# GpSimd makes 15 of 64 scan read-outs, late loads on the SP queue, and a program end in halves of experts

## The chip, the cores and the metric

The kernel runs on one core of one Trainium2 chip. The core has five engines with queues of their own: TensorE (PE; its weight loads are listed as PEld), VectorE (DVE), ScalarE (ACT), GpSimd (POOL) and SyncE (SP), which here only issues transfers. They are tied together by semaphores alone. The metric is the device time of one execution in microseconds (us). All data are random draws from a fixed seed.

## What is computed

A tower of two layers over 4 sequences of 512 tokens with 128 features (2048 tokens):

```python
h = W_emb.T[tokens] + W_pos
h = h + attention(layernorm(h))        # 8 heads, a bias per key column from the edges
h = h + gate * (layernorm(h) @ We[i] + be[i])   # i, gate: one of 16 experts for each sequence
h = h + mamba(layernorm(h))            # below
h = h + moe(layernorm(h))              # below
```

The two parts that the change touches:

```python
def mamba(x):                          # 256 inner channels, 16 states
    xi, z = split(x @ W_in);  xc = silu(conv4(xi) + conv_b)
    dtr, Bm, Cm = split(xc @ W_xproj); dt = softplus(dtr @ W_dt + b_dt); A = -exp(A_log)
    for t in range(512):               # for each sequence, channel d and state s
        s[d, n] = s[d, n] * exp(dt[t, d] * A[d, n]) + dt[t, d] * xc[t, d] * Bm[t, n]
        y[t, d] = sum_n s[d, n] * Cm[t, n]
    return layernorm((y + xc * D) * silu(z) @ W_out + x) * gamma + beta

def moe(x):                            # 16 experts, each takes its 128 best tokens
    probs = softmax(x @ gate_w);  scores, tok = top_k(probs.T, 128)
    y = (gelu(x[tok] @ w1 + b1) @ w2 + b2) * scores
    return scatter_add(tok, y) + gelu(x @ sw1 + sb1) @ sw2 + sb2
```

## The kernel before, in words

The program is written by hand engine by engine; the order on each engine is that of its function, and each wait names a semaphore and a count. Tokens lie in 16 tiles of 128.

**Scan stage.** 64 units u = (sequence, state), 16 to a sequence, each on 128 partitions and 2 x 512 columns (two halves of the channels). For a unit, ACT writes the decays exp(dt*A) to PSUM (`decay_of`, L781), POOL multiplies dt*x by the row of B (`drive_of`, L571), DVE scans (`scan_of`, L1109, into `state`) and makes the read-out, state times the row of C (`read_of`, L1119, into `read_out`). PE spreads the row of C over the partitions (`spread_c`, L1483, from a three-part bf16 copy `c_stack`) and adds the read-out into the sum y in PSUM with an identity (`add_y`, L1498). `drive`, `state` and `read_out` have four buffers each, decays and spread rows two. Rows of B come from DRAM in pairs, broadcast to all partitions (`rows_of`, on SP). After each sequence DVE multiplies y by silu(z) (`gate_y`). Within the stage DVE also finishes dt for the last two sequences (`dt_of`, L1086 and L1088). Ahead of unit 32, ACT issues the 17 loads of constants for the moe part.

**Search, base, one-hot.** After the last norms the threshold of each expert is found bit by bit on DVE, with one PE sum a step. The shared MLP runs beside it on PE and ACT (`shared`, L837). When all four sequences of it are done, POOL adds it to `h` (L597), and `out` is filled with that base. DVE then ranks the picked tokens and makes one-hot tiles (`hot_b`, `val_b`, `hot_a`, L1250 to L1259); PE counts with them in two halves of 8 experts (L1590), DVE takes the diagonal and spreads it, PE turns it (L1597), and DVE copies the token indices to `idx_t` (L1278).

**Experts.** POOL gathers the rows of expert e (L607) and, `AHEAD` = 5 experts later, scatters the result of an earlier one, adding in memory (L621, even experts to `out`, odd ones to `odd_d`); a scatter waits for the one two before it to land. PE transposes the rows and makes both products, the second with a one-row product that adds b2 (L1622); DVE adds b1 (L1285) and scales by the score (L1294, `routed`). At the very end `odd_d` is added to `out`.

Of the kernel before, what the change touches and what calls it, by code (L numbers as in the profile page):

```python
# [48 lines left out]
ROW_PAIRS = 4  # L49
ROUTE = D + E1  # L50
# [4 lines left out]
AHEAD = 5  # L55
# [66 lines left out]
BANK_USE = {piece: k for k, piece in enumerate(p for now in SLOTS for p in now if p[0] in BANK_USES)}  # L122


def tower_kernel(nc, ids, emb, pos, edges, wanted, absent, attrs, ebw, ident, identb, ones,
# [7 lines left out]
    with ctx:  # L133
# [6 lines left out]
        def dram(name, shape, dt=F32):  # L140
# [100 lines left out]
        dbl = dbl_mem[0:32].rearrange("p k n -> p (k n)")  # L241
# [9 lines left out]
        b_row = sb("b_row", [P, ROW_PAIRS, 2, N], F32, mam)  # L251
        mam.close()
# [20 lines left out]
        b2_sb = sb("b2_sb", [1, E1, D], F32, moe)  # L273
# [46 lines left out]
        b_d = dram("b_d", [DS, T])  # L320
# [24 lines left out]
        lane_in, ffn_in, mamba_in, moe_in, moe_w_in = (  # L345
            sem(n) for n in ("lane_in", "ffn_in", "mamba_in", "moe_in", "moe_w_in"))
# [14 lines left out]
        row_b_in = [sem(f"row_b_in{j}") for j in range(ROW_PAIRS)]  # L361
        c_full = sem("c_full")
# [4 lines left out]
        logits_full, shifted, exped, probs_done, probs_turned, prob_x_done = (  # L367
            sem(n) for n in ("logits_full", "shifted", "exped", "probs_done", "probs_turned", "prob_x_done"))
        route_out = sem("route_out")
        counted, summed, bit_step = sem("counted"), sem("summed"), sem("bit_step")  # L370
        thr_ready, thr_turned = sem("thr_ready"), sem("thr_turned")
# [9 lines left out]
        added = [sem("added_even"), sem("added_odd")]  # L381
        zeroed, shared_done, merged = sem("zeroed"), sem("shared_done"), sem("merged")
# [23 lines left out]
        def _(sp):  # L406
# [22 lines left out]
            sp.dma_start(lane_sb[:], lane).then_inc(lane_in, 16)  # L429
# [12 lines left out]
            def rows_of(k):  # L442

                b, n = 2 * k // DS, 2 * k % DS
                if k >= ROW_PAIRS:
                    sp.wait_ge(drive_full, 2 * (k - ROW_PAIRS) + 2)
                if n == 0:
                    sp.wait_ge(b_out[b], 16)
                sp.dma_start(b_row[:, k % ROW_PAIRS], b_d[n:n + 2, b * N:(b + 1) * N].partition_broadcast(P)
                             ).then_inc(row_b_in[k % ROW_PAIRS], 16)  # L450

            for b in range(B):
                sp.wait_ge(dbl_done, b + 1)
# [28 lines left out]
        def _(pool):  # L482
# [152 lines left out]
        def _(act):  # L635
# [101 lines left out]
            def projected(b):  # L737
                act.wait_ge(dbl_full, b + 1)
                nc.scalar.copy(dbl[:, b * N:(b + 1) * N], ps[0:32, b, :]).then_inc(dbl_done, 1)
# [62 lines left out]
            act.wait_ge(late_c_done, B - 2)  # L802
            for dst, src in ((gw_sb, gate_w), (same_sb, same_expert), (bits_sb, bit_values),
                             (before_sb, before), (onesb_sb, onesb), (start_sb, run_start), (ai_sb, a_iota),
                             (bi_sb, b_iota), (tile_sb, tile_of), (own_sb, own_expert), (own_a_sb, own_a),
                             (sw1_sb, sw1),
                             (sw2_sb, sw2), (sb1_sb, sb1), (sb2_sb, sb2), (b1_sb, b1), (b2_sb, b2)):
                act.dma_start(dst[:], src).then_inc(moe_in, 16)
# [910 lines left out]
```

## Time and profile before

| what | value |
|---|---|
| median of 3 runs | 713.28 us (709.84 to 713.65) |
| the profiled execution | 712.55 us, of which the span is 710.7 us |
| busy, share of the span | PE 66%, DVE 72%, ACT 38%, POOL 40% |
| scan stage, 306 to 541 | 235 us |
| experts, 641 to the end | 70 us |

The span goes from the first to the last instruction on the engines; the execution has 1.85 us around it. A busy share is an average over stages with different owners, so what an edit is worth is read in its stage. Times in the rows are counted from the span's start.

### The profile page before, as it was taken

The page shows a single profiled execution, that of the slowest core. Times are in us where ns is not written, and L with a number is a line of the kernel's source. Part 1 is how long each engine was busy: PE and PEld are TensorE (multiplying, and loading weights), DVE is VectorE, ACT ScalarE, POOL GpSimd, SP SyncE. Part 2 cuts the span into 40 slices and gives each one's busy share as a digit, 9 for nine tenths or more (in the row PEclk, how much of TensorE's full clock was granted, in tenths as well). Part 3 has the DMA queues.
Part 4 walks back from the last instruction along what each step waited for, and adds up shares of the span by engine and source line. Part 5 has one row for each costly group of instructions (what it writes and reads, how often), then busy time and mean ns, then how long its engine had stood idle before and what let it go on. Part 6 is the DMA issues. An engine that isn't in the chain of part 4 may idle for free. (4 is left out here: it accounts for less than half of the span.)

```text
span 710.7 us, 5910 instructions
## 1 busy us (share of the span) xinstructions
PE 468.9 (66%) x1812; PEld 227.6 (32%) x1819; DVE 512.3 (72%) x904; ACT 269.5 (38%) x407; POOL 285.0 (40%) x213
## 2 busy tenths in 40 slices
PE   0413579998987756946666666667767468727980
PEld 0301212233324433312222222222225345526870
DVE  2771787878713669699999989999997557782330
ACT  0220325655572143976433224343331624311320
POOL 5740000300002224278765565676732610015872
PEclk9955757999999588769998898999999569955995
DMA  7195601700000000714321242322004920021334
GB/s 198 41 119 56 89 19 54 92 2 1 2 2 13 3 15 1 125 59 90 89 76 53 68 134 79 89 73 76 30 0 175 359 65 0 1 59 34 44 40 70
DMA packets 35686, 46.04 MB, mean 65 GB/s; under 512 B 9337, under 2 KB 23938, under 8 KB 34498
## 3 DMA queue, kind: packets, MB, share of 16 engines
q1 hardware_dynamic: 28214, 37.60, 22.2%
q0 software_dynamic: 4432, 6.43, 5.8%
q10 hardware_dynamic: 3011, 1.65, 0.9%
q8 instruction: 14, 0.23, 0.1%
q14 instruction: 15, 0.12, 0.1%
HBM read 34.74 MB, written 5.52 MB: 57 GB/s over the span
## 5 line engine op out<-in xcount | busy, mean ns | idle before, releaser
L571 POOL TENSOR_TENSOR drive<-dtx,b_row 128x1024 f32<-128x1024 f32 x64 | 150.5, 2356 | 75.5 <-DVE state L1109 65.8
L1498 PE MATMUL ps<-read_out,id_f 128*128 128x512 f32 x256 | 132.6, 643 | 69.5 <-DVE read_out L1119 69.4
L1109 DVE TENSOR_TENSOR_SCAN state<-ps,drive 128x1024 f32<-128x1024 f32 x64 | 145.9, 2280 | 4.6 <-ACT ps L781 4.6
L781 ACT ACTIVATE ps<-dt,a_neg 128x511 f32<-128x511 f32 x128 | 82.9, 681 | 132.2 <-DVE state L1109 123.9
L1018 DVE TENSOR_REDUCE nmax<-ps 128x1 f32<-128x512 f32 x128 | 82.8, 687 | 33.2 <-PE ps L1354 31.8
L1498 PEld LDWEIGHTS ps<-read_out,id_f 128*128 128x128 f32 x256 | 46.9, 200 | 145.8 <-DVE read_out L1119 109.5
L715 ACT ACTIVATE probs_mem<-ps 128x1024 f32<-128x1024 f32 x64 | 62.8, 1026 | 43.8 <-PE ps L1372 42.9
L1119 DVE TENSOR_TENSOR read_out<-state,ps 128x1024 f32<-128x1024 f32 x64 | 76.3, 1194 | 0.4 <-PE ps L1483 0.2
L1354 PE MATMUL ps<-k_stack,q_stack 99*128 99x512 bf16 x128 | 56.4, 452 | 25.6 <-DVE nmax L1018 13.1
L499 POOL TENSOR_SCALAR vare<-mv 128x4 f32<-128x4 f32 x20 | 4.9, 247 | 99.0 <-DVE mv L876 98.5
L1372 PE MATMUL ps<-q_stack,k_stack 102*128 102x512 bf16 x128 | 41.3, 413 | 0.6 <-ACT probs_mem L715 0.5
L1354 PEld LDWEIGHTS ps<-k_stack,q_stack 99*128 99x128 bf16 x128 | 12.8, 101 | 75.1 <-DVE nmax L1018 56.6
L401 POOL DMA_DIRECT2D k_stack<-qk_part x6 | 3.3, 553 | 83.1 <-PE ps L1372 83.1
L1382 PE MATMUL ps<-probs_mem,v_aug 128*32 128x512 f32 x256 | 35.0, 623 | 0.8 <-ACT probs_mem L715 0.8
L1307 PE MATMUL ps<-id_f,xn 128*128 128x128 f32 x16 | 4.4, 432 | 35.5 <-DVE xn L883 35.5
L1483 PE MATMUL ps<-c_stack,pick_sb 128*128 128x512 bf16 x57 | 22.8, 400 | 7.0 <-DVE dtx L1077 6.5
L1285 DVE TENSOR_TENSOR pre<-ps,b_sb 128x512 f32<-128x512 f32 x16 | 11.1, 691 | 20.6 <-PE ps L1613 20.6
L607 POOL DMA_INDIRECT rows<-route_d,idx_t x16 | 15.7, 984 | 21.2 <-DVE idx_t L1278 16.6
L597 POOL TENSOR_TENSOR h<-h,shared 128x2048 f32<-128x2048 f32 x1 | 4.5, 4493 | 48.2 <-ACT shared L837 48.2
L503 POOL TENSOR_TENSOR rstd<-vare,minus_half 128x4 f32<-128x4 f32 x20 | 21.5, 1075 | 1.7
L1187 DVE TENSOR_SCALAR_CACHE_REDUCE hits_x<-prob_x,cand 128x256 f32<-128x256 f32 x45 | 19.2, 476 | 1.0 <-DVE cand L1200 0.5
L1613 PE MATMUL ps<-rowsT,w_sb 128*128 128x128 f32 x128 | 19.5, 303 | 0.0
(259 smaller groups left out, 791.6 us busy)
## 6 DMA issues: line engine op xcount, KB each, us to landing
b_row<-b_d SPq DMA_DIRECT2D x32, 512.0 KB, 4.8
w_sb<-w SPq DMA_DIRECT2D x8, 1024.0 KB, 13.0
k_stack<-qk_part SPq DMA_DIRECT2D x18, 128.0 KB, 5.2
q_stack<-qk_part SPq DMA_DIRECT2D x18, 128.0 KB, 6.0
probs_mem<-key_d SPq DMA_DIRECT2D x4, 512.0 KB, 6.9
odd_d<-zero_sb SPq DMA_DIRECT2D x1, 1024.0 KB, 5.2
route_d<-xn SPq DMA_DIRECT2D x1, 1024.0 KB, 5.3
out<-h SPq DMA_DIRECT2D x1, 1024.0 KB, 5.1
```

The source lines that it names most:

```text
L503: nc.gpsimd.tensor_tensor(rstd[:, tiles], vare[:, tiles], minus_half[:], ALU.pow).then_inc(ln_rstd, 1)
L571: nc.gpsimd.tensor_tensor(drive[:, u % 4, :].rearrange("p (k n) -> p k n", n=N), dtx[:, :, b * N:(b + 1) * N], b_row[:, u // 2 % ROW_PAIRS ...
L715: nc.scalar.activation(probs[:, g % 2, hh, 2 * j:2 * j + 2, :], ps[:, 2 + 2 * j:4 + 2 * j, :], ACT.Exp).then_inc(expo_read, 1)
L781: ins = nc.scalar.activation(ps[:, 2 * (u % 2) + half, 1:], dt[:, half, b * N + 1:(b + 1) * N], ACT.Exp, scale=a_neg[:, half, n:n + 1])
L1018: nc.vector.tensor_reduce(nmax[:, g % 2, hh * TB + j:hh * TB + j + 1], ps[:, n % 2, :], AX.X, ALU.max, negate=True).then_inc(scores_read, 1)
L1109: nc.vector.tensor_tensor_scan(state[:, u % 4, :], ps[:, 2 * (u % 2):2 * (u % 2) + 2, :].rearrange("p k n -> p (k n)"), drive[:, u % 4, :] ...
L1119: nc.vector.tensor_tensor(read_out[:, u % 4, :].rearrange("p (k n) -> p k n", n=N), state[:, u % 4, :].rearrange("p (k n) -> p k n", n=N), ...
L1354: mm(ps[:, n % 2, :], q_stack[0:ROWS_A, b % 3, hh, tile_cols(j)], k_stack[0:ROWS_A, b % 3, hh, :], start=True, stop=True).then_inc(scores_ ...
L1372: ins = mm(ps[:, 2 + t, :], k_stack[0:ROWS_B, b % 3, hh, tile_cols(t)], q_stack[0:ROWS_B, b % 3, hh, :], start=True, stop=True)
L1382: ins = mm(ps[32 * i:32 * i + 32, 6, :], v_aug[:, b * TB + j, g * G + i, :], probs[:, k % 2, i, j, :], start=(j == 0), stop=(j == TB - 1))
L1483: mm(ps[:, 6 + u % 2, :], pick_sb[:, n, :], c_stack[:, b * N:(b + 1) * N], start=True, stop=True).then_inc(c_full, 1)
L1498: ins = mm(ps[:, 4 + half, :], id_f[:], read_out[:, u % 4, half * N:(half + 1) * N], start=False, stop=True, skip_group_check=True)
```

## The change

In words: (1) POOL makes the read-outs of units 5, 9, ... 61 (`pool_read_of`). A row of C for them, in f32, is loaded by broadcast from DRAM (`c_row_of`, two buffers in the old place of `xi`); to this end 48 instead of 32 partitions of the projection are copied and stored. DVE skips them, and PE adds each of them one unit later than its number (`ADDS`). (2) The 17 loads move from ACT to SP, between row loads 18 and 19 (`load_moe`); b2 is now broadcast to 128 partitions, 1 MB. The load of `lane` counts on another semaphore. (3) POOL adds the base in four quarters, each when its sequence of the shared MLP is done. (4) The one-hot tiles are made in halves of experts, and the first half's indices are finished ahead of the second half's count on PE. (5) `AHEAD` is 8. (6) b2 is scaled by the score on ACT (`scale_b2`) and added by DVE with the scaling, in place of PE's one-row product. Some semaphores are merged.

```diff
+POOL_EVERY, POOL_AT = 4, 1
-AHEAD = 5
+AHEAD = 8
...
+def on_pool(u):
+    return u >= POOL_EVERY and u % POOL_EVERY == POOL_AT
...
+ADDS = [v for u in range(SCAN_UNITS) if not on_pool(u) for v in ((u, u - 1) if u and on_pool(u - 1) else (u,))]
...
+            def c_row_of(m):
...
+                if m == 0:
+                    sp.wait_ge(conv_done, NH * B)
+                if m >= 2:
+                    sp.wait_ge(pool_read, m - 1)
+                sp.dma_start(c_row[:, m % 2], bc_d[DS + n, b * N:(b + 1) * N].partition_broadcast(P)
+                             ).then_inc(row_c_in[m % 2], 16)
...
+                sp.dma_start(b2_sb[:], b2[0].partition_broadcast(P)).then_inc(moe_in, 16)
...
             for k in range(ROW_PAIRS, SCAN_UNITS // 2):
                 rows_of(k)
+                if k % 2:
+                    c_row_of((k - 3) // 2)
+                if k == 18:
+                    load_moe()
...
+            def pool_read_of(m):
+
+                u = pool_unit(m)
+                pool.wait_ge(row_c_in[m % 2], 16 * (m // 2 + 1))
+                pool.wait_ge(scanned, u + 1)
+                pool.wait_ge(y_added, ADD_AT[u - POOL_EVERY])
+                nc.gpsimd.tensor_tensor(read_out[:, u % 4, :].rearrange("p (k n) -> p k n", n=N),
+                                        state[:, u % 4, :].rearrange("p (k n) -> p k n", n=N),
+                                        c_row[:, m % 2:m % 2 + 1, :].to_broadcast([P, NH, N]),
+                                        ALU.mult).then_inc(pool_read, 1)
+
+            def drive_and_read(u):
+                drive_of(u)
+                if u >= 3 and on_pool(u - 3):
+                    pool_read_of((u - 3) // POOL_EVERY - 1)
...
-            pool.wait_ge(shared_done, B + 1)
-            nc.gpsimd.tensor_tensor(h[:], h[:], shared[:].rearrange("p (i d) -> p i d", d=D),
-                                    ALU.add).then_inc(base_done, 1)
+            for b in range(B):
+                tiles = slice(b * TB, (b + 1) * TB)
+                pool.wait_ge(shared_done, b + 2)
+                nc.gpsimd.tensor_tensor(h[:, tiles, :], h[:, tiles, :], shared[:, b * N:(b + 1) * N].rearrange(
+                    "p (i d) -> p i d", d=D), ALU.add).then_inc(base_done, 1)
...
+            def scale_b2(e):
+                if e >= 2:
+                    act.wait_ge(routed_done, e - 1)
+                nc.scalar.mul(b2_scaled[:, e % 2, :], b2_sb[:, e, :], rows[:, e, D + e:D + e + 1]).then_inc(b2_done, 1)
...
-                if u >= 4:
-                    dve.wait_ge(read_full, u - 3)
+                if u >= 4 and on_pool(u - 4):
+                    dve.wait_ge(pool_read, (u - 4) // POOL_EVERY)
+                elif u >= 4:
+                    dve.wait_ge(read_full, READ_AT[u - 4])
...
-                if u:
+                if u and not on_pool(u - 1):
                     read_of(u - 1)
...
+            spread_idx(0)
+            keep_idx(0)
+            spread_idx(1)
+            keep_idx(1)
...
-                nc.vector.tensor_scalar(routed[:, e, :], ps[:, 3 + 2 * (e % 2), 0:P],
-                                        rows[:, e, D + e:D + e + 1], None, ALU.mult).then_inc(routed_done, 1)
+                dve.wait_ge(b2_done, e + 1)
+                nc.vector.scalar_tensor_tensor(routed[:, e, :], ps[:, 3 + 2 * (e % 2), 0:P],
+                                               rows[:, e, D + e:D + e + 1], b2_scaled[:, e % 2, :], ALU.mult,
+                                               ALU.add).then_inc(routed_done, 1)
...
+            count_slots(0)
+            turn_idx(0)
+            count_slots(1)
+            turn_idx(1)
```

Three places in the order of the engines, before and now. The first is POOL's queue from the last preparation of `c_stack` to the norms, which is the whole scan stage; before:

```order
L558 COPY c_stack<-c_mid 32x512
L559 TENSOR_TENSOR c_stack<-sel_mem,c_mid 32x512
L571 TENSOR_TENSOR drive<-dtx,b_row 128x1024 x16
L581 TENSOR_TENSOR c_stack<-sel_mem,c_mid 32x512 x2
L571 TENSOR_TENSOR drive<-dtx,b_row 128x1024 x48
L498 TENSOR_SCALAR shift<-mv 128x4
```

Now the queue begins so (`xi` is the memory of `c_row`), and the pair of one read-out and four drives repeats to the end:

```order
L608 TENSOR_TENSOR c_stack<-sel_mem,c_mid 32x512
L620 TENSOR_TENSOR drive<-dtx,b_row 128x1024 x9
L631 TENSOR_TENSOR read_out<-state,xi 128x1024
L620 TENSOR_TENSOR drive<-dtx,b_row 128x1024 x4
L631 TENSOR_TENSOR read_out<-state,xi 128x1024
L620 TENSOR_TENSOR drive<-dtx,b_row 128x1024 x3
L646 TENSOR_TENSOR c_stack<-sel_mem,c_mid 32x512 x2
```

The read-out of unit 5 stands behind the drive of unit 8, and so on. The second place is PE at the end of the scan stage, up to the output projection; before:

```order
L1483 MATMUL ps<-c_stack,pick_sb 128x512
L1498 MATMUL ps<-read_out,id_f 128x512 x2
L1483 MATMUL ps<-c_stack,pick_sb 128x512
L1498 MATMUL ps<-read_out,id_f 128x512 x4
L1518 MATMUL ps<-wout_sb,sz 128x128 x32
```

Now:

```order
L1564 MATMUL ps<-c_stack,pick_sb 128x512
L1582 MATMUL ps<-read_out,id_f 128x512 x2
L1564 MATMUL ps<-c_stack,pick_sb 128x512
L1582 MATMUL ps<-read_out,id_f 128x512 x6
L1602 MATMUL ps<-wout_sb,sz 128x128 x32
```

Two products are one unit: three units are added at the end, 62, 61 and 63, instead of two. The third place is POOL from the base to the first scatters; before:

```order
L597 TENSOR_TENSOR h<-h,shared 128x2048
L607 DMA rows<-route_d,idx_t 128x144 x6
L621 DMA out<-routed,idx_t 2048x128
L607 DMA rows<-route_d,idx_t 128x144
L621 DMA odd_d<-routed,idx_t 2048x128
```

Now:

```order
L665 TENSOR_TENSOR h<-h,shared 128x512 x4
L675 DMA rows<-route_d,idx_t 128x144 x9
L689 DMA out<-routed,idx_t 2048x128
L675 DMA rows<-route_d,idx_t 128x144
L689 DMA odd_d<-routed,idx_t 2048x128
```

Nine gathers instead of six stand ahead of the first scatter, so seven instead of ten alternate with scatters.

## Rows read from the trace of the kernel before

**Rows 1.** The page, part 5: the costliest groups, with the idle time before them.

```profile
L571 POOL TENSOR_TENSOR drive<-dtx,b_row 128x1024 f32<-128x1024 f32 x64 | 150.5, 2356 | 75.5 <-DVE state L1109 65.8
...
L1109 DVE TENSOR_TENSOR_SCAN state<-ps,drive 128x1024 f32<-128x1024 f32 x64 | 145.9, 2280 | 4.6 <-ACT ps L781 4.6
```

**Rows 2.** Windows: busy us by engine (instructions), granted clock, DMA share, GB/s; scan stage.

```profile
306.00:541.00 235.00, 157.08 (x331) 57.49 (x339) 226.50 (x141) 92.11 (x139) 152.73 (x66) 0.93 0.26 69
```

**Rows 3.** Timeline (start, us, what, [idle before, releaser]) inside the scan stage.

```profile
404.35 2.28 DVE L1109 TENSOR_TENSOR_SCAN state<-ps,drive 128x1024 f32<-128x1024 f32 x1
406.55 1.20 DVE L1119 TENSOR_TENSOR read_out<-state,ps 128x1024 f32<-128x1024 f32 x1
406.78 2.36 POOL L571 TENSOR_TENSOR drive<-dtx,b_row 128x1024 f32<-128x1024 f32 x1 [0.96 <-DVE state L1109]
...
407.66 2.28 DVE L1109 TENSOR_TENSOR_SCAN state<-ps,drive 128x1024 f32<-128x1024 f32 x1
```

**Rows 4.** Timeline at a dt instruction of VectorE within the scan stage.

```profile
379.45 2.35 POOL L571 TENSOR_TENSOR drive<-dtx,b_row 128x1024 f32<-128x1024 f32 x1 [1.26 <-DVE state L1109]
380.34 2.55 DVE L1086 TENSOR_TENSOR dt<-dt,dtx 128x1024 f32<-128x1024 f32 x1
```

**Rows 5.** Timeline where ScalarE issues the loads: the decay and scan behind them.

```profile
426.10 2.52 ACT L781 ACTIVATE ps<-dt,a_neg 128x511 f32<-128x511 f32 x4 [8.20 <-issue]
...
427.43 2.29 DVE L1109 TENSOR_TENSOR_SCAN state<-ps,drive 128x1024 f32<-128x1024 f32 x1 [3.13 <-ACT ps L781]
```

**Rows 6.** Timeline of TensorE's adds of one unit, early in the scan stage.

```profile
326.04 3.33 PE L1498 MATMUL ps<-read_out,id_f 128*128 128x512 f32 x4 [2.69 <-DVE read_out L1119]
```

**Rows 7.** Timeline, the last two adds of the scan stage.

```profile
536.88 3.70 PE L1498 MATMUL ps<-read_out,id_f 128*128 128x512 f32 x8 [1.11 <-DVE read_out L1119]
```

**Rows 8.** Timeline, the search and what follows it.

```profile
589.01 0.60 ACT L837 ACTIVATE shared<-ps 128x512 f32 x1 [4.33 <-PE ps L1564]
...
590.04 0.16 DVE L1198 TENSOR_TENSOR gained<-reached,bits_sb 128x1 int32<-128x1 f32 x1 [0.15 <-DVE reach L1195]
...
620.20 4.49 POOL L597 TENSOR_TENSOR h<-h,shared 128x2048 f32<-128x2048 f32 x1 [48.20 <-ACT shared L837]
...
620.96 4.01 DVE L1238 TENSOR_TENSOR picked<-picked,even 128x256 f32<-128x256 f32 x1
```

**Rows 9.** Timeline, one-hot work on VectorE and the second half's count on TensorE.

```profile
629.29 2.29 DVE L1250 TENSOR_TENSOR hot_b<-bi_sb,slot_b 128x2048 bf16<-128x2048 bf16 x1
...
632.76 4.49 DVE L1259 TENSOR_TENSOR hot_a<-ai_sb,slot_b 128x2048 bf16<-128x2048 bf16 x2
...
637.31 1.89 PE L1590 MATMUL ps<-val_b,hot_a 128*128 128x128 bf16 x16 [0.25 <-DVE hot_a L1259]
```

**Rows 10.** Timeline of GpSimd, the program's end.

```profile
641.31 1.11 POOL L607 DMA_INDIRECT rows<-route_d,idx_t  x1 [16.62 <-DVE idx_t L1278]
642.73 0.95 POOL L607 DMA_INDIRECT rows<-route_d,idx_t  x1 [0.30 <-issue]
...
652.78 1.64 POOL L621 DMA_INDIRECT out<-routed,idx_t  x1 [4.09 <-DVE routed L1294]
...
661.39 0.99 POOL L607 DMA_INDIRECT rows<-route_d,idx_t  x1 [0.30 <-issue]
...
664.57 0.98 POOL L607 DMA_INDIRECT rows<-route_d,idx_t  x1 [0.30 <-issue]
...
693.73 1.56 POOL L621 DMA_INDIRECT out<-routed,idx_t  x1 [0.30 <-issue]
695.87 1.56 POOL L621 DMA_INDIRECT odd_d<-routed,idx_t  x1 [0.58 <-issue]
```

**Rows 11.** Timeline, two experts on VectorE and a bias product on TensorE.

```profile
663.18 0.35 DVE L1294 TENSOR_SCALAR routed<-ps,rows 128x128 f32<-128x128 f32 x1 [0.81 <-PE ps L1624]
...
664.08 0.48 PE L1622 MATMUL ps<-b_sb,ones_f 1*128 1x128 f32 x2
...
665.69 0.35 DVE L1294 TENSOR_SCALAR routed<-ps,rows 128x128 f32<-128x128 f32 x1 [0.81 <-PE ps L1624]
```

More of the change, by code:

```diff
@@ L122, with pool_unit @@
 BANK_USE = {piece: k for k, piece in enumerate(p for now in SLOTS for p in now if p[0] in BANK_USES)}
+def on_pool(u):
+    return u >= POOL_EVERY and u % POOL_EVERY == POOL_AT
+def pool_unit(m):
+    return POOL_EVERY * (m + 1) + POOL_AT
+DVE_READS = [u for u in range(SCAN_UNITS) if not on_pool(u)]
+ADDS = [v for u in range(SCAN_UNITS) if not on_pool(u) for v in ((u, u - 1) if u and on_pool(u - 1) else (u,))]
+ADD_AT = {u: k + 1 for k, u in enumerate(ADDS)}
+READ_AT = {u: k + 1 for k, u in enumerate(DVE_READS)}
 def tower_kernel(nc, ids, emb, pos, edges, wanted, absent, attrs, ebw, ident, identb, ones,
@@ L251, in tower_kernel @@
         b_row = sb("b_row", [P, ROW_PAIRS, 2, N], F32, mam)
+        c_row = xi[:].rearrange("p k b n -> p (k b n)")[:, -2 * N:].rearrange("p (j n) -> p j n", n=N)
         mam.close()
@@ L361, in tower_kernel @@
         row_b_in = [sem(f"row_b_in{j}") for j in range(ROW_PAIRS)]
+        row_c_in = [sem(f"row_c_in{j}") for j in range(2)]
+        pool_read = sem("pool_read")
         c_full = sem("c_full")
@@ L428, in _ @@
             sp.dma_start(k_stack[ROW_MAX:ROWS_B], ones).then_inc(row_in, 16)
-            sp.dma_start(lane_sb[:], lane).then_inc(lane_in, 16)
+            sp.dma_start(lane_sb[:], lane).then_inc(ffn_in, 16)
             sp.dma_start(wg_sb[:], wg0).then_inc(ffn_in, 16)
@@ L800, in _ @@
                 decay_of(u)
[L802 to L808, printed above, removed]
             for u in range(2 * DS, SCAN_UNITS):
@@ L837, in _ @@
                 nc.scalar.activation(shared[:, bass.ds(i * N, N)], ps[:, 7, :], ACT.Copy).then_inc(shared_done, 1)
-            act.wait_ge(hot_done, 1)
-            nc.scalar.activation(val_b[:].rearrange("p e i k b -> p (e i) k b")[:, :, 0, :], hot_b[:], ACT.Copy,
-                                 scale=lane_sb[:]).then_inc(val_done, 1)
+            for g in range(2):
+                part, cols = slice(g * B1, (g + 1) * B1), slice(g * B1 * NT, (g + 1) * B1 * NT)
+                act.wait_ge(hot_done, 2 * g + 1)
+                nc.scalar.activation(val_b[:, part].rearrange("p e i k b -> p (e i) k b")[:, :, 0, :],
+                                     hot_b[:, cols], ACT.Copy, scale=lane_sb[:]).then_inc(val_done, 1)
             def rows_turn(e):
@@ L858, in _ @@
                     rows_turn(e + 2)
+                scale_b2(e)
         @block.vector
@@ L1263, in _, with spread_idx @@
                     ALU.is_equal).then_inc(hot_done, 1)
-            for g in range(2):
+            def spread_idx(g):
                 dve.wait_ge(idx_full, g + 1)
@@ L1275, in _, with keep_idx @@
                     ALU.mult).then_inc(idx_spread, 1)
-            for g in range(2):
+            def keep_idx(g):
                 dve.wait_ge(idx_turned, g + 1)
@@ L1482, in spread_c @@
                     pe.wait_ge(late_mid_done, 2 * (B - 2))
-                mm(ps[:, 6 + u % 2, :], pick_sb[:, n, :], c_stack[:, b * N:(b + 1) * N], start=True,
+                mm(ps[:, 6 + j % 2, :], pick_sb[:, n, :], c_stack[:, b * N:(b + 1) * N], start=True,
                    stop=True).then_inc(c_full, 1)
@@ L1506, in _ @@
             spread_c(1)
-            for u in range(SCAN_UNITS):
+            for u in ADDS:
                 if u % DS == 0:
@@ L1510, in _ @@
                 add_y(u)
-                if u + 2 < SCAN_UNITS:
-                    spread_c(u + 2)
+                if not on_pool(u) and READ_AT[u] + 1 < len(DVE_READS):
+                    spread_c(READ_AT[u] + 1)
             for b in range(B):
@@ L1583, in _, with count_slots @@
                stop=True).then_inc(ranks_full, 1)
-            pe.wait_ge(val_done, 1)
-            for g in range(2):
-                pe.wait_ge(hot_done, g + 2)
+            def count_slots(g):
+                pe.wait_ge(val_done, g + 1)
+                pe.wait_ge(hot_done, 2 * g + 2)
                 if g:
@@ L1593, in _, with turn_idx @@
                 ins.then_inc(idx_full, 1)
-            for g in range(2):
+            def turn_idx(g):
                 pe.wait_ge(idx_spread, g + 1)
```

117 lines of the change are left out of this document (67 added, 50 removed).

## The prediction

> **What bounds the kernel now.** The page's groups come first [rows 1]: the scan line L1109 on VectorE (DVE) has only 4.6 us of idle time ahead of 64 instructions, while GpSimd (POOL) waits 65.8 us at L571 for those scans. So DVE sets the pace of the scan stage and POOL has room. The timeline inside the stage [rows 3] gives the beat: a scan starts at 404.35, the read-out of the unit before it at 406.55, the next scan at 407.66. That is 2.20 us for a scan and 1.11 us for a read-out, 3.31 us a unit, with no idle time; a POOL drive takes 2.36 us and had waited 0.96 us. The stage lasts from about 306 to 541 [rows 2], a third of the span. The other place with a single owner is the program's end, on POOL's timeline [rows 10]: from the first gather at 641.31 to the last scatter at 695.87 POOL issues gathers and scatters, mostly 3.18 us a pair without a wait (661.39 to 664.57), and TensorE (PE) and DVE wait for its rows.
>
> **Scan stage: what goes, what comes.** Fifteen read-outs leave DVE: 15 x 1.11 = 16.7 us. POOL gets fifteen multiplies of the shape of a drive (128x1024, two SBUF inputs, one of them broadcast over the halves). The trace has no read-out on POOL; the nearest row is L571, mean 2356 ns [rows 1], and I take 2.36 us. Per four units POOL needs 5 x 2.36 = 11.8 us, DVE 4 x 2.20 + 3 x 1.11 = 12.1 us: DVE stays the bound, by 0.3 us. The margin is thin, but there is a lead: the drive at 406.78 [rows 3] is made for a scan four units on, at 404.35 + 4 x 3.31 = 417.6, so it lies ready 8.5 us early. The read-out of unit u stands behind drive u+3 and starts when scan u ends; the scan that overwrites its state is u+4, and PE adds unit u after unit u+1, so all who need it have units to spare. Bounds: at 1.20 us, DVE's own time, nothing changes, since DVE is the bound; from 12.1 - 4 x 2.36 = 2.7 us upwards it costs 15 x (r - 2.7) less the lead, so at r = 3.5 us between 3 and 12 us.
>
> The Trainium skill's GPSIMD Engine Reference, section 4.1 Engine selection, speaks against the move: elementwise work with two inputs belongs on VectorE, GpSimd being about twice as slow. The trace agrees on the ratio (2.36 against 1.20 us). By the rule alone each move would lose 1.2 us, 18 us in all; that would hold where POOL is on the path, and [rows 1, 3] show it waiting.
>
> **The loads.** ACT's 17 issues before unit 32 hold its decay for 8.20 us, and a scan waits 3.13 us for it [rows 5]: minus 3.1 us. On SP they stand between row loads 18 and 19 and bring a 1 MB broadcast of b2. Load 18 is released by drive 29 and load 19 feeds drive 38; between them lie ten POOL instructions, 10 x 2.36 = 23.6 us, and then drive 38's own lead. About 8 us of issue and a late landing fit. Without that cover it would be one stall of some 10 us. The c_row loads wait for a read-out that POOL finishes before the drive for which the next row load waits, so they hold nothing up. The lane load keeps its place in the queue.
>
> **Two costs in the stage.** (1) Four dt instructions of DVE read two SBUF tiles. In [rows 4] one takes 2.55 us: POOL's drive runs until 381.80 and DVE's instruction ends 1.09 us later, so it waited some 1.3 us for POOL; this happens twice now. With POOL busier the second of each pair may wait too. Bounds: nothing more, or 4 x 2.36 - 2 x 1.3 = 6.8 us. While DVE pauses, POOL soon comes to a read-out whose scan isn't done and stands still, so I take 1.2 us. (2) At the end PE adds units 62, 61 and 63 after the last read-out but one, instead of 62 and 63. Two units take 3.70 us [rows 7]: one more is 1.9 us, and the last gate waits for it. Stage: -16.7 - 3.1 + 1.2 + 1.9 = **-16.7 us**.
>
> **Search and base.** One POOL add of 4.49 us starts at 620.20, and the DVE multiply at 620.96 takes 4.01 us, ending 0.28 us after POOL's add [rows 8]. Now the last quarter runs to 620.20 + 1.12 = 621.32 and the multiply to 621.6: minus 3.4 us. The other three quarters fall into the search. The first: shared is ready at 589.61, POOL starts 0.15 us later (as after the scan in [rows 3]) and runs to 590.88; DVE's two-input instruction at 590.04 waits 0.84 us [rows 8], and the search is one chain. Three of these: plus 2.5 us (bounds 0 and 3 x 1.12 = 3.4). The skill's SBUF — State Buffer, Who interferes with whom, states it as a rule: a VectorE instruction with two SBUF inputs and a GpSimd instruction that reads SBUF exclude each other for the whole instruction. The rows agree, and by both the cut in four gives at one place and takes at three. Net **-0.9 us**.
>
> **Program end.** From the end of DVE's one-hot work (632.76 + 4.49 = 637.25) to the first gather at 641.31 it is 4.1 us, and 1.9 of these are the second half's count on PE [rows 9, 10], which the first half's indices no longer wait for. Six one-hot pieces instead of four cost some 0.3 us: the first gather starts at 639.7. The second half is ready about 2 us later than it was, for gather 8, which comes ten microseconds on, and for PE's start, which the first landing holds about as long. Nine gathers at 0.95 + 0.31 = 1.26 us now stand ahead of the first scatter: it can start at 651.2. That is also the old distance of 11.5 us from the first gather to the first scatter, which waited for the first expert, and that loses its bias product. Then seven scatter-gather pairs, 7 x 3.18, to 673.5, and eight scatters, which alternate 1.86 and 2.14 us as the last ones do now (idle 0.30 and 0.58, [rows 10]), 4.0 a pair: the last at 689.5 instead of 695.87. PE at 2.51 us an expert, 0.48 of it the bias product that goes [rows 11], would end its sixteenth near 651 + 15 x 2.0 = 682, at the old pace near 689, so POOL stays the owner. ACT's new product of b2 and DVE's third operand lie in such waits as DVE's 0.81 us for PE in each expert [rows 11]; uncovered they would slow PE's pace toward the old one, which still suffices. After the last scatter nothing changes. **-6.4 us**.
>
> **Sum.** -16.7 - 0.9 - 6.4 = -24.0. The profiled execution took 712.55 us (span 710.7): 688.6. The median of the runs is 0.7 above that execution: **689 us**.
>
> **Rivals.**
> *PE falls behind at half clock, and the locks bite.* There a unit's add takes 3.33 us [rows 6], four of them 13.3 and the spreads besides, more than DVE's new 12.1. The stage's granted clock of 0.93 [rows 2] means 2 x 0.07 x 235 = 33 us at the lower level. If the four read-out buffers don't cover it, about 33 x (1 - 12.1/15) = 6 us come back, and with the full dt locks 5 more: 693 to 700 us. Against it: the excess is there before too (3.33 against 3.31) and DVE did not wait.
> *More than the sum.* The locks of the search and of dt miss, and the extra add lies under a wait: 3 to 6 us less, 683 to 686.
> *POOL owns the stage: slower.* If a read-out of fresh state took much longer than a drive, DVE would wait for it at the overwrite, and PE, whose adds are in order, would hold back the spreads. At r = 4.0 us, 15 x 1.3 less up to 8.5 come back: 700 to 709. The kernel is slower from r = 4.3 (no lead) or 4.9 (lead kept); at r = 5.5, 722 or more. The skill's engine rule would end here if POOL were the owner. Against it: 64 drives beside scans and read-outs average 2356 ns [rows 1].
> *The change doesn't do all it says.* The loads delay a row load after all (10 us) and the scatters stay as far apart as landings set them (-3 instead of -6.4): 700 us or a little more, still faster.
>
> **How the numbers follow.** Forecast (686 to 692) 0.66; more than the sum 0.09; half clock and locks, or late loads, 0.17; POOL the owner with little change 0.04, with a loss 0.04. The range 683 to 697 leaves out under 2 in 10. Half a per cent, 3.6 us, is about what a measurement of this kernel can tell from no change: faster 0.91, same 0.05, slower 0.04.
>
> **What would show it.** POOL read-outs of about 2.36 us with idle time before them that ends with a scan; once in four units two scans in a row on DVE, 2.20 us apart; no wait of 3 us for ACT at unit 34; three places in the search with a two-input instruction lengthened by some 0.8 us, and the multiply after the last quarter under 1 us; the first scatter right behind the ninth gather. Wrong would be: scans that wait for POOL or for PE's spreads, read-outs above 2.7 us, drives that wait for rows near unit 38, scatters that wait for routed.

## The result, and the profile after

The changed kernel takes 690.72 us (median of 4 runs, 689.01 to 691.77) against 713.46 (709.84 to 719.23) of the kernel before beside it: a ratio of 0.967, 95% interval 0.960 to 0.974. The forecast was 689, the range 683 to 697. The profiled execution took 690.71 us, of which the span is 688.9; before it was 712.55 and 710.7.

First the page, part 5, and the window of the scan stage, which answer to [rows 1] and [rows 2].

```profile
L620 POOL TENSOR_TENSOR drive<-dtx,b_row 128x1024 f32<-128x1024 f32 x64 | 148.8, 2355 | 12.0 <-DVE dtx L1156 9.7
L1179 DVE TENSOR_TENSOR_SCAN state<-ps,drive 128x1024 f32<-128x1024 f32 x64 | 144.5, 2277 | 1.5 <-ACT ps L849 1.5
...
L631 POOL TENSOR_TENSOR read_out<-state,xi 128x1024 f32<-128x1024 f32 x15 | 35.3, 2356 | 18.6 <-DVE state L1179 16.5
```
```profile
306.00:526.00 220.00, 156.96 (x325) 61.06 (x326) 211.55 (x126) 93.24 (x139) 185.75 (x81) 0.88 0.34 95
```

A read-out on POOL takes what a drive takes, 2356 ns, and the fifteen still wait 18.6 us in all, 16.5 of them for a scan. DVE's scans wait only 1.5 us, none of it for POOL, and the 3.1 us behind the loads of [rows 5] are gone. The timeline inside the stage shows the new order. The wait of 4.68 us ahead of this read-out is not the usual one: it stands behind DVE's work on dt, a second one like it (4.67 us) stands behind the other dt work, and most of the others are under 1 us:

```profile
399.41 1.20 DVE L1190 TENSOR_TENSOR read_out<-state,ps 128x1024 f32<-128x1024 f32 x1
...
399.63 2.35 POOL L631 TENSOR_TENSOR read_out<-state,xi 128x1024 f32<-128x1024 f32 x1 [4.68 <-DVE state L1179]
400.52 4.47 DVE L1179 TENSOR_TENSOR_SCAN state<-ps,drive 128x1024 f32<-128x1024 f32 x2
401.95 9.28 POOL L620 TENSOR_TENSOR drive<-dtx,b_row 128x1024 f32<-128x1024 f32 x4
...
404.90 1.20 DVE L1190 TENSOR_TENSOR read_out<-state,ps 128x1024 f32<-128x1024 f32 x1
```

Once in four units two scans follow each other, without a read-out between them as there was in [rows 3]. The costs of the stage stand in DVE's timeline at dt (2.55 us in [rows 4]) and in TensorE's last adds ([rows 7]: 3.70 us for two units; in these rows a unit's add counts as four products):

```profile
376.55 3.21 DVE L1154 TENSOR_TENSOR dt<-dt,dtx 128x1024 f32<-128x1024 f32 x1
...
393.05 2.98 DVE L1154 TENSOR_TENSOR dt<-dt,dtx 128x1024 f32<-128x1024 f32 x1
```
```profile
518.28 7.11 PE L1582 MATMUL ps<-read_out,id_f 128*128 128x512 f32 x12 [3.29 <-DVE read_out L1190]
...
525.52 1.23 DVE L1199 TENSOR_TENSOR sz<-ps,sz 128x1024 f32<-128x1024 f32 x1 [6.17 <-PEq L1587]
```

Behind the stage, the timeline shows a quarter of the base holding an instruction of the search, and the multiply at the end all but free ([rows 8]: 4.01 us):

```profile
574.17 1.27 POOL L665 TENSOR_TENSOR h<-h,shared 128x512 f32<-128x512 f32 x1 [17.36 <-ACT shared L898]
...
574.61 0.84 DVE L1269 TENSOR_TENSOR gained<-reached,bits_sb 128x1 int32<-128x1 f32 x1 [0.15 <-DVE reach L1266]
...
608.04 0.72 DVE L1309 TENSOR_TENSOR picked<-picked,even 128x256 f32<-128x256 f32 x1
```

And POOL's timeline at the end, against [rows 10] (the first scatter stands right behind the ninth gather):

```profile
623.97 1.11 POOL L675 DMA_INDIRECT rows<-route_d,idx_t  x1 [15.49 <-DVE idx_t L1351]
...
634.15 0.94 POOL L675 DMA_INDIRECT rows<-route_d,idx_t  x1 [0.30 <-issue]
635.40 1.64 POOL L689 DMA_INDIRECT out<-routed,idx_t  x1 [0.30 <-DVE routed L1373]
...
674.02 1.55 POOL L689 DMA_INDIRECT odd_d<-routed,idx_t  x1 [0.53 <-issue]
```

DVE's first scan and last gate, which bound the scan stage, before and after:

```profile
308.80 4.56 DVE L1109 TENSOR_TENSOR_SCAN state<-ps,drive 128x1024 f32<-128x1024 f32 x2
...
540.71 1.23 DVE L1128 TENSOR_TENSOR sz<-ps,sz 128x1024 f32<-128x1024 f32 x1 [2.76 <-PEq L1503]
```
```profile
309.84 4.56 DVE L1179 TENSOR_TENSOR_SCAN state<-ps,drive 128x1024 f32<-128x1024 f32 x2
```

The difference of the spans, by these landmarks (us; gathers and scatters by their starts):

| stretch | before | after | change | forecast |
|---|---|---|---|---|
| up to the first scan | 308.8 | 309.8 | +1.0 | 0 |
| first scan to the end of the last gate | 233.1 | 216.9 | -16.2 | -16.7 |
| last gate to first gather | 99.4 | 97.2 | -2.2 | -2.5 |
| first gather to last scatter | 54.6 | 50.0 | -4.5 | -4.8 |
| behind it | 14.8 | 14.9 | 0 | 0 |
| sum | 710.7 | 688.9 | -21.8 | -24.0 |

The first scan starts between 307.2 and 311.6 us in the profiles of the twelve experiments below, most of which change nothing ahead of it, so the +1.0 of the first row lies within the scatter between executions.

### The profile page after: what moved, and what is told of

The parts are those of the page before. It is cut to its first block and busy times, and to the rows that moved or that the text cites. A ratio compares the mean times of both kernels' runs of the same rounds, so it can differ in the third digit from the quotient of the medians.

```text
span 688.9 us, 5874 instructions
## 1 busy us (share of the span) xinstructions
PE 456.9 (66%) x1772; PEld 223.0 (32%) x1772; DVE 495.3 (72%) x891; ACT 274.1 (40%) x424; POOL 318.5 (46%) x231
## 5 line engine op out<-in xcount | busy, mean ns | idle before, releaser
L1582 PE MATMUL ps<-read_out,id_f 128*128 128x512 f32 x256 | 136.4, 670 | 54.4 <-DVE read_out L1190 54.4
L620 POOL TENSOR_TENSOR drive<-dtx,b_row 128x1024 f32<-128x1024 f32 x64 | 148.8, 2355 | 12.0 <-DVE dtx L1156 9.7
L1179 DVE TENSOR_TENSOR_SCAN state<-ps,drive 128x1024 f32<-128x1024 f32 x64 | 144.5, 2277 | 1.5 <-ACT ps L849 1.5
L1582 PEld LDWEIGHTS ps<-read_out,id_f 128*128 128x128 f32 x256 | 51.7, 211 | 130.1 <-DVE read_out L1190 77.6
L1190 DVE TENSOR_TENSOR read_out<-state,ps 128x1024 f32<-128x1024 f32 x49 | 58.4, 1194 | 0.0
L631 POOL TENSOR_TENSOR read_out<-state,xi 128x1024 f32<-128x1024 f32 x15 | 35.3, 2356 | 18.6 <-DVE state L1179 16.5
L665 POOL TENSOR_TENSOR h<-h,shared 128x512 f32<-128x512 f32 x4 | 5.1, 1266 | 46.6 <-ACT shared L898 46.6
L675 POOL DMA_INDIRECT rows<-route_d,idx_t x16 | 15.6, 976 | 20.1 <-DVE idx_t L1351 15.5
L1564 PE MATMUL ps<-c_stack,pick_sb 128*128 128x512 bf16 x49 | 19.8, 409 | 6.6 <-DVE dtx L1145 6.2
```

Source lines behind the costliest of these rows:

```text
L620: nc.gpsimd.tensor_tensor(drive[:, u % 4, :].rearrange("p (k n) -> p k n", n=N), dtx[:, :, b * N:(b + 1) * N], b_row[:, u // 2 % ROW_PAIRS ...
L631: nc.gpsimd.tensor_tensor(read_out[:, u % 4, :].rearrange("p (k n) -> p k n", n=N), state[:, u % 4, :].rearrange("p (k n) -> p k n", n=N), ...
L1179: nc.vector.tensor_tensor_scan(state[:, u % 4, :], ps[:, 2 * (u % 2):2 * (u % 2) + 2, :].rearrange("p k n -> p (k n)"), drive[:, u % 4, :] ...
L1190: nc.vector.tensor_tensor(read_out[:, u % 4, :].rearrange("p (k n) -> p k n", n=N), state[:, u % 4, :].rearrange("p (k n) -> p k n", n=N), ...
L1582: ins = mm(ps[:, 4 + half, :], id_f[:], read_out[:, u % 4, half * N:(half + 1) * N], start=False, stop=True, skip_group_check=True)
```

## Experiments

All are edits of the changed kernel. Its own length from the first scan to the last gate is 216.9 us, and from the first gather to the last scatter 50.05 us.

### What the read-outs bring: all 64 on VectorE

```diff
-    return u >= POOL_EVERY and u % POOL_EVERY == POOL_AT
+    return False
...
-            pool_read_of(POOL_READS - 1)
```

(The loads of C rows go too.)

> The changed kernel with all 64 read-outs on VectorE again, nothing else undone. Theory (the read-outs that left VectorE are the larger part of the gain): 15 x 1.11 = 16.7 us come back in the stage, less the longer dt instructions (1.1 us) and the longer tail of adds (3.4 us) that go: 12.2 us, so about 703 us against 690.7; the stretch from the first scan to the last gate goes from 216.9 us to about 229, and no wait for ScalarE near unit 32 returns. Rival (the loads, the base and the program's end made the gain, and the scan stage has another owner): within 3 us of 690.7.

705.29 us, ratio to the kernel before 0.990 (0.985 to 0.994). DVE's timeline, first scan and last gate:

```profile
311.62 4.56 DVE L1175 TENSOR_TENSOR_SCAN state<-ps,drive 128x1024 f32<-128x1024 f32 x2
...
539.87 1.22 DVE L1195 TENSOR_TENSOR sz<-ps,sz 128x1024 f32<-128x1024 f32 x1 [2.75 <-PEq L1583]
```

The stage is 229.5 us long, 12.6 more, where 12.2 was worked out; the gate waits 2.75 us again and both dt instructions take 2.55. No wait for ACT near unit 32 came back. The rival falls: the read-outs are the largest part of the gain. The loads' move alone, without the read-outs', makes the stage 3.7 us shorter than it was before the change (229.5 against 233.1).

### What the move of the loads brings: back on ScalarE

```diff
-                if k == 18:
-                    load_moe()
...
+            load_moe()
             for u in range(2 * DS, SCAN_UNITS):
                 decay_of(u)
```

> The changed kernel with its 17 late loads on ScalarE again, ahead of the decay of unit 32. Theory: the idle time of some 8 us on ScalarE returns and one scan waits for it again, 3.1 us as before or up to 4.3, since two scans stand back to back there and VectorE uses two decays in 4.4 instead of 5.5 us: 693.8 to 695. Rival one (the wait is absorbed, because VectorE now waits elsewhere): 690.7. Rival two (the loads cost the SP queue something that the trace does not show): below 690.

695.83 us, ratio 0.977 (0.973 to 0.980). The timeline behind the loads:

```profile
410.60 4.46 DVE L1178 TENSOR_TENSOR_SCAN state<-ps,drive 128x1024 f32<-128x1024 f32 x2
...
419.85 2.52 ACT L836 ACTIVATE ps<-dt,a_neg 128x511 f32<-128x511 f32 x4 [8.95 <-issue]
421.18 2.29 DVE L1178 TENSOR_TENSOR_SCAN state<-ps,drive 128x1024 f32<-128x1024 f32 x1 [5.01 <-ACT ps L836]
```

Both rivals fall, and the theory's size (at most 4.3 us) is too small. Of ACT's 8.95 us 5.01 reach DVE, before 3.13 of 8.20 [rows 5]: one read-out of 1.11 us less stands between the scans ahead of the wait, and the issue took 0.75 us longer. The two together make the 1.9 us of difference; why the issue took longer is not shown. So the two edits don't simply add up. The stage is 222.5 us long here: the read-outs' move alone shortens it by 10.6 us (from 233.1), the loads' move alone by 3.7, both by 16.2.

### How much room GpSimd has: each of its read-outs made twice

```diff
+                nc.gpsimd.tensor_tensor(read_out[:, u % 4, :].rearrange("p (k n) -> p k n", n=N),
+                                        state[:, u % 4, :].rearrange("p (k n) -> p k n", n=N),
+                                        c_row[:, m % 2:m % 2 + 1, :].to_broadcast([P, NH, N]),
+                                        ALU.mult).then_inc(first_read, 1)
+                pool.wait_ge(first_read, m + 1)
                 nc.gpsimd.tensor_tensor(read_out[:, u % 4, :].rearrange("p (k n) -> p k n", n=N),
```

> The changed kernel, in which GpSimd makes each of its 15 read-outs twice (the second writes the same values), which is a read-out of about 4.8 us. By the prediction's pricing of a slow read-out GpSimd is the owner above 2.7 us: 15 x (4.8 - 2.7) = 31 us less a lead of up to 8.5 us, so 713 to 722 us, VectorE waits for GpSimd's drives or read-outs once in four units, and GpSimd has next to no idle time in the stage. Rival (GpSimd has far more room than the 0.3 us in four units, since its waits of 18.6 us in the stage are not all lead): below 708.

704.38 us, ratio 0.987 (0.983 to 0.991): the rival. Groups of POOL and of DVE in the stage:

```profile
L620 POOL TENSOR_TENSOR drive<-dtx,b_row 128x1024 f32<-128x1024 f32 x64 | 152.6, 2417 | 10.0 <-DVE dtx L1161 9.7 <-DVE state L1184 0.2
L631 POOL TENSOR_TENSOR read_out<-state,xi 128x1024 f32<-128x1024 f32 x15 | 35.3, 2355 | 1.1 <-issue 0.9
L636 POOL TENSOR_TENSOR read_out<-state,xi 128x1024 f32<-128x1024 f32 x15 | 35.3, 2353 | 1.2
```
```profile
L1184 DVE TENSOR_TENSOR_SCAN state<-ps,drive 128x1024 f32<-128x1024 f32 x64 | 144.5, 2276 | 14.7 <-POOL drive L620 12.5 <-ACT ps L854 2.2
```

POOL is the owner now: DVE's scans wait 12.5 us for drives. But 35.3 us more work on POOL made the stage only 13.9 us longer (230.9), because 17.5 us of it went into waits that POOL had ahead of its read-outs (18.6 before, 1.1 now). The 13.9 are too few by 1.7: in this execution the last adds took 5.42 instead of 7.11 us (last section), so with the same tail the stage would be 15.6 us longer. The step that priced this counted only the regular beat, 12.1 against 11.8 us, and left out the pauses of DVE's queue, above all dt, in which POOL catches up (4.67 and 4.68 of the 18.6 us).

### Where that room lies: units 19 and 23 on GpSimd too

```diff
+POOL_UNITS = sorted(list(range(POOL_EVERY + POOL_AT, SCAN_UNITS, POOL_EVERY)) + [19, 23])
...
-    return u >= POOL_EVERY and u % POOL_EVERY == POOL_AT
+    return u in POOL_UNITS
```

(On top of the combined kernel below.)

> The combined kernel (units 61, 62, 63 in order, quarters at step starts), in which GpSimd also makes the read-outs of units 19 and 23. In the combined kernel GpSimd waits 4.67 and 4.68 us before its read-outs of units 21 and 25, because VectorE works on dt there. Theory (GpSimd's room lies in such pauses, and VectorE alone sets the pace): 2 x 1.11 = 2.2 us less, about 682.9 against 685.1, and the two idle times on GpSimd fall to about 2.3 us. Rival (what VectorE saves goes into longer holds of its two-input dt instructions by the busier GpSimd, up to 1.3 us each): within 1 us of 685.1.

684.46 us, ratio 0.962 (0.959 to 0.965), against 0.961 of the combined kernel: the rival. The stage is 213.6 us long in this kernel and 213.5 in the combined one, by DVE's first scan and last gate, here and there:

```profile
309.48 4.56 DVE L1183 TENSOR_TENSOR_SCAN state<-ps,drive 128x1024 f32<-128x1024 f32 x2
...
521.80 1.23 DVE L1203 TENSOR_TENSOR sz<-ps,sz 128x1024 f32<-128x1024 f32 x1 [2.75 <-PEq L1591]
```
```profile
309.78 4.57 DVE L1182 TENSOR_TENSOR_SCAN state<-ps,drive 128x1024 f32<-128x1024 f32 x2
...
522.05 1.22 DVE L1202 TENSOR_TENSOR sz<-ps,sz 128x1024 f32<-128x1024 f32 x1 [2.76 <-PEq L1590]
```

The timeline at dt in this kernel, by engine:

```profile
375.08 2.00 DVE L1158 TENSOR_TENSOR dt<-dt,dtx 128x1024 f32<-128x1024 f32 x1
...
377.12 3.25 DVE L1160 TENSOR_TENSOR dtx<-dt,xc 128x1024 f32<-128x1024 f32 x1
```
```profile
373.66 2.35 POOL L633 TENSOR_TENSOR read_out<-state,xi 128x1024 f32<-128x1024 f32 x1
375.97 6.60 POOL L622 TENSOR_TENSOR drive<-dtx,b_row 128x1024 f32<-128x1024 f32 x2
```

The two read-outs fill POOL's waits (18.6 to 10.2 us), and the four dt instructions of DVE, which read two SBUF tiles, take 10.9 instead of 8.6 us (2.00, 3.25, 2.43, 3.25 against 3.20, 1.23, 2.98, 1.22): the 2.2 us that two read-outs less save on DVE are paid back at once. The room on POOL lies where DVE has the work that POOL's reading holds up.

### The tail: unit 61 added in its turn

```diff
+ADDS[-3:] = [SCAN_UNITS - 3, SCAN_UNITS - 2, SCAN_UNITS - 1]
 ADD_AT = {u: k + 1 for k, u in enumerate(ADDS)}
```

Three kernels (this one, the base at the start of a step, and both together) ran beside the changed kernel, measured once more as their base:

> The changed kernel itself, as the base for the three kernels beside it: 690.7 us, within 1.5 us.

691.45 us, ratio 0.970 (0.968 to 0.971).

> The changed kernel, in which TensorE adds units 61, 62, 63 in this order instead of 62, 61, 63. Unit 61's read-out is ready on GpSimd at 514.12, and TensorE stands still from 514.99 to 518.28, so its add should lie in that hole. Theory (the third add and the half clock behind the hole are the whole of the longer tail): the adds ahead of the last gate fall from 7.11 to 3.6 or 3.7 us, the gate's wait from 6.17 to about 2.8, the time by 3.4 us to about 687.3. Rival (the half clock comes from the quiet stretch before and stays for the last two adds): the gate waits 4 us or more and the gain is 1.9 us or less.

687.16 us, ratio 0.963 (0.961 to 0.965). TensorE's last adds:

```profile
512.84 1.99 PE L1583 MATMUL ps<-read_out,id_f 128*128 128x512 f32 x4 [0.78 <-DVE read_out L1191]
514.87 1.88 PE L1583 MATMUL ps<-read_out,id_f 128*128 128x512 f32 x4
...
518.33 3.70 PE L1583 MATMUL ps<-read_out,id_f 128*128 128x512 f32 x8 [1.58 <-DVE read_out L1191]
```

Unit 61 is added at 514.87, in the hole, and the last two units take 3.70 us, as before the change; the gate waits 2.75 instead of 6.17 us. All 3.4 us of the longer tail are gone, so they came from the order of the adds: the third unit's add, and the half clock (1.2 instead of 2.4 GHz, last section) behind the pause of 3.29 us. Here the pause is 1.58 us.

### The base: quarters at the start of a step, and the base in one

```diff
                 pool.wait_ge(shared_done, b + 2)
+                if b < B - 1:
+                    pool.wait_ge(bit_step, 4 * (4 * (b + 1) + 1) + 1)
```

> The changed kernel, in which each of GpSimd's first three quarters of the base waits for the start of the next step of the search, where VectorE counts with one SBUF tile for 1.24 us. Theory (the quarters cost the search the time in which VectorE's two-input instruction is held, 0.68 + 0.62 + 1.09 us): the three instructions last 0.16 us again, the quarter of 1.27 us lies under the counting, and the time falls by 2.4 us to about 688.3. Rival one (the counting itself slows down or the next two-input instruction, which is not on the chain, is held so long that it is): less than 1 us. Rival two (the lengthened instructions were made up for later in the search): no change.

686.58 us (685.71 to 692.85), ratio 0.966 (0.963 to 0.969). The timeline at the first quarter:

```profile
572.15 0.48 DVE L1260 TENSOR_SCALAR_CACHE_REDUCE hits_x<-prob_x,cand 128x256 f32<-128x256 f32 x1
572.29 1.27 POOL L667 TENSOR_TENSOR h<-h,shared 128x512 f32<-128x512 f32 x1 [18.31 <-DVE cand L1273]
...
574.24 0.16 DVE L1271 TENSOR_TENSOR gained<-reached,bits_sb 128x1 int32<-128x1 f32 x1
```

The quarter lies under the counting, and all instructions of the kind that took 0.84, 0.78 and 1.25 us take 0.16. The last eleven steps of the search are 27.6 us long, in the changed kernel beside it 30.0: the 2.4 us that were expected. The rest of the gain in this execution is, for the most part, its tail (5.42 us of adds, last section). So the median, 4.9 us below the 691.45 of the changed kernel beside it, is not the price of this edit.

The opposite edit, one add after the last quarter's data:

```diff
-            for b in range(B):
...
+            pool.wait_ge(shared_done, B + 1)
+            nc.gpsimd.tensor_tensor(h[:], h[:], shared[:].rearrange("p (i d) -> p i d", d=D),
+                                    ALU.add).then_inc(base_done, B)
```

> The changed kernel with the base added in one instruction after the last quarter of the shared part, as before. Theory, by the rows of the changed kernel: the search gets back 0.68 + 0.62 + 1.09 = 2.4 us and the multiply at the end waits 3.3 us longer (4.0 instead of 0.72), so 0.9 us longer in all, about 691.8, and the first gather 0.9 us later. Rival (the cut in four is a loss, since the whole add now begins earlier against the multiply): the first gather 1 us or more earlier.

692.56 us, ratio 0.974 (0.970 to 0.977). The timeline after the search:

```profile
604.95 4.50 POOL L663 TENSOR_TENSOR h<-h,shared 128x2048 f32<-128x2048 f32 x1 [48.10 <-ACT shared L896]
...
605.69 4.04 DVE L1307 TENSOR_TENSOR picked<-picked,even 128x256 f32<-128x256 f32 x1
```

From the last gate to the first gather it is 98.2 us, in both profiles of the changed kernel 97.2: plus 1.0, as worked out (0.9). The rival falls, though the medians alone, 692.56 against 690.7 and 691.5, would not show 1 us.

### The program's end: AHEAD, the index order, the bias product

```diff
-AHEAD = 8
+AHEAD = 5
```

> The changed kernel with AHEAD = 5. Theory: the first scatter goes out after six gathers, but waits for the first expert at 633.2 and stands 2.2 us earlier than now (635.4); ten pairs at 3.18 and five scatters at 2.05 follow instead of seven and eight: 633.4 + 31.8 + 10.3 = 675.5 for the last scatter, 1.5 us later than 674.0; about 692. Rival (AHEAD alone made the 4.5 us of the program's end): 694 or more, the distance from the first gather to the last scatter near 54.6 us again.

691.23 us, ratio 0.972 (0.968 to 0.975). POOL's timeline:

```profile
623.24 1.11 POOL L675 DMA_INDIRECT rows<-route_d,idx_t  x1 [15.49 <-DVE idx_t L1351]
...
632.66 1.64 POOL L689 DMA_INDIRECT out<-routed,idx_t  x1 [2.05 <-DVE routed L1373]
...
674.53 1.56 POOL L689 DMA_INDIRECT odd_d<-routed,idx_t  x1 [0.31 <-issue]
```

First gather to last scatter: 51.3 us, 1.2 more. So `AHEAD` is worth 1.2 of the 4.5 us with the other edits in place. The remaining 3.3 us, against the kernel before with the same `AHEAD`, are these: the first scatter stands 9.4 us behind the first gather, before 11.5 [rows 10], and the scatters behind it wait 1.2 us less, 1.0 of it at the one at 691.86 that waited 1.33 us for `routed`. The first expert is earlier because TensorE's products for it are faster. Windows around them, before and here (granted clock third from the end):

```profile
649.00:652.50 3.50, 3.50 (x15) 3.05 (x15) 1.04 (x2) 0.78 (x3) 0.00 (x0) 0.50 0.09 26
```
```profile
629.20:632.10 2.90, 2.90 (x21) 2.90 (x20) 1.46 (x3) 1.35 (x4) 1.11 (x2) 0.74 0.20 51
```

The second set of products took 2.08 us at 0.50, the lower level (1.2 GHz), and 1.08 at 0.74; before, the bias product of 0.79 us stood ahead of it as well. No run separates the clock from the bias there. And 1.2 understates `AHEAD`: with nine gathers first, the scatter starts 11.4 us behind the first gather, late enough for the slow first expert too (`routed` ended 11.2 us behind it before). By these rows `AHEAD` alone, in the kernel before, would have brought most of the 4.5 us; that is an estimate that no run tests.

```diff
             spread_idx(0)
-            keep_idx(0)
             spread_idx(1)
+            keep_idx(0)
...
             count_slots(0)
-            turn_idx(0)
             count_slots(1)
+            turn_idx(0)
```

> The changed kernel, in which both halves are counted before the first is turned, and VectorE spreads both before it copies the first half's indices, as before; the one-hot pieces stay in halves. By the prediction the first gather comes 1.9 us later (one count on TensorE). By the rows of the changed kernel, in which the second count is ready at 621.3 and now ends at 623.2 with the turn and the copy behind it, 0.9 to 1.4 us later. In both the last scatter shifts by as much, to 691.6 to 692.6 us. Rival (the first landings or PE's start set the end): no change.

691.30 us, ratio 0.972 (0.969 to 0.975). From the end of the one-hot work (620.14 on DVE here) to the first gather it is 4.08 us, in the changed kernel 2.77, before 4.06: the order is worth 1.3 us, not 1.9, because the second count (from 620.24, 1.87 us) runs in part beside DVE's spreading of the first half.

```diff
+                o = ps[:, 3 + 2 * (e % 2), 0:P]
+                mm(o, ones_f[0:1, :], b2_sb[0:1, e, :], start=True, stop=False)
...
-                scale_b2(e)
```

> The changed kernel with b2 added by TensorE's one-row product again, and ScalarE's scaled copy gone. Theory (GpSimd's issue of gathers and scatters owns the program's end): the sixteen products of 0.48 us, 7.7 us in all, put TensorE's last expert near 672.5, still ahead of the last scatter at 674.0, and the time stays within 1 us of 690.7. Rival (TensorE's pace sets the end): 5 to 7.7 us longer, 696 to 698.

689.88 us, ratio 0.968 (0.964 to 0.971). The timeline of two experts on DVE, and POOL's last scatter:

```profile
631.94 0.35 DVE L1371 TENSOR_SCALAR routed<-ps,rows 128x128 f32<-128x128 f32 x1 [0.81 <-PE ps L1710]
...
634.45 0.35 DVE L1371 TENSOR_SCALAR routed<-ps,rows 128x128 f32<-128x128 f32 x1 [0.81 <-PE ps L1710]
...
673.00 1.55 POOL L689 DMA_INDIRECT odd_d<-routed,idx_t  x1 [0.56 <-issue]
```

PE's pace is 2.51 us an expert again (1.89 without the product), and the last scatter ends up 50.4 us behind the first gather (622.57) instead of 50.05. POOL's queue owns the program's end; with `AHEAD` at 8 the bias edit brings nothing that can be measured. With 5, where scatters waited for `routed`, it was not tested.

### Both improvements together

> Both of these edits together. Theory: the two lie in different stages and add up, 3.4 + 2.4 = 5.8 us, about 684.9. Rival (one of them only moves a wait): no better than the better of the two alone.

685.14 us, ratio to the kernel before 0.961 (0.959 to 0.963), 6.3 us below the changed kernel beside it. In the profiles the stage is 3.5 us shorter than there (213.5 against 217.0) and the stretch from the last gate to the first gather 2.3 (94.9 against 97.2): the two add up to the 5.8 that were expected. The medians of the single edits, 4.3 and 4.9 us lower, would add up to more; the second of them was profiled with the short tail. This is the best version here, with the one of 17 read-outs not to be told from it.

## Why the prediction was right

**Read-outs, -16.7.** Right in kind and size: undone, they cost 12.6 us net of dt and the tail, which is 16.7 less 1.1 and 3.4 within half a microsecond. With the loads still on ACT they would have brought 10.6, so the term holds only together with the move of the loads, as the sum assumed. The price of 2.36 us taken from the drives was the price found (2.356). The Trainium skill's GPSIMD Engine Reference, section 4.1 Engine selection, sends elementwise work to VectorE, with GpSimd about twice as slow for two inputs. The trace bears out the ratio (2356 against 1194 ns), not the advice for this place: what POOL loses per read-out lies in waits it had.

**Loads, -3.1.** Right that they hide on SP: POOL's 12.0 us of waits at its drives are for dt and scans, none for a row. The term was sized for the old beat; in the new one the same loads on ACT cost a wait of 5.0 us.

**dt locks, +1.2.** Measured 1.1 (3.21 and 2.98 against 2.55 twice). The bound of 6.8 us was not reached; two more read-outs at this place showed the next 2.3. SBUF — State Buffer, Who interferes with whom, in the Trainium skill says that a VectorE instruction with at most one SBUF input, outside the 2-port performance modes, does not contend with GpSimd. The trace agrees: the scans, with one operand in PSUM, take 2277 ns beside a POOL that is busy for 185.8 us of the stage, before 2280 beside 152.7.

**Tail, +1.9.** Mis-sized: +3.4 (the gate waits 6.17 instead of 2.76 us). One more unit costs 1.7 us (5.42 us for three units at full clock, 3.70 for two); the other 1.7 is half clock, which the step left out. The order of three adds undoes both.

**Search and base, -0.9.** Right: the base in one costs 1.0 us. Its parts were 2.4 (forecast 2.5) of holds in the search and 3.3 (3.4) gained at the multiply. A quarter takes 1.27, not 1.12 us.

**Program end, -6.4.** Right in mechanism: first scatter right behind the ninth gather, POOL the owner, PE's product without weight at this `AHEAD`. Of the parts, the index order was 1.3 instead of 1.9 and the rest 4.5 instead of 4.8. That the first expert would also come 2 us earlier, at a higher clock, was not foreseen and not needed.

**The rivals.** "Half clock and locks" cost the 1.7 us in the tail and the 1.1 at dt. The stage's granted clock fell further than before, 0.88 against 0.93, and still no scan waited for TensorE. "POOL owns the stage" was priced too steeply: from 2.7 us a read-out was to cost nearly its full excess, 23 to 31 us at 4.8; it cost 13.9, or 15.6 with the same tail. By that run, the change would turn to a loss not from 4.3 or 4.9 us but, as an estimate, beyond 5.3 (4.8 and the 8 to 9 us left to 713, spread over 15 read-outs).

That leaves 2.2 us between the sum of -24.0 and the -21.8 of the profiled executions: 0.5 in the stage (1.5 in the tail, less 1.0 gained in tenths of a microsecond along it, which no term had: that the stage came out so close is in part luck), 0.3 between the gate and the first gather, 0.3 at the end, and 1.0 ahead of the stage that lies within the scatter.

## What to carry to other kernels

Work moved to a slower engine was free here as far as it fitted that engine's waits, and these are counted over the whole stage, pauses included, not from the regular beat alone; whether they can be used depends on what the first engine does just then, since an instruction of it with two SBUF inputs can be held by the mover's reads, as dt was here (3.21 against 2.55 us). When work moves, look at the order of its consumer at the very end of the stage: an item that is ready early but queued late costs a full turn there. Work that holds another engine's instruction should be released by that engine's own step counter, at the start of a stretch that it doesn't disturb.

## What the runs showed that was not expected

TensorE stands still for 3.3 us ahead of the last adds, and what follows isn't the same in every execution. Windows of the four microseconds behind the pause, in the changed kernel and in the one with quarters at step starts (granted clock third from the end):

```profile
518.20:522.20 4.00, 3.92 (x5) 1.65 (x6) 1.16 (x2) 0.00 (x0) 0.00 (x0) 0.57 0.00 0
```
```profile
517.10:521.10 4.00, 3.95 (x9) 1.82 (x10) 1.12 (x1) 0.00 (x0) 0.00 (x0) 1.00 0.00 0
```

Up to there the two kernels are the same. After the same work and the same idle time of 3.29 us the granted clock is 0.57 in one, which is mostly the lower level (1.2 GHz), and 1.00 in the other (2.4 GHz); the twelve products take 7.11 and 5.42 us. Of the nine profiled executions with this tail seven show 7.11 us and two 5.42 (this one and that with doubled read-outs). So in these runs such a pause cost 1.7 us or nothing; the program does not settle which, and no run shows what does.
